# An LSTM on one core: the last three steps' recurrent product in two column halves

**Profiler page.** One profiled execution on the slowest core, in us unless ns is written; L12 is line 12 of the kernel. 1 busy time (PEld: TensorE's weight loads), 2 busy tenths in 40 slices (PEclk: granted clock), 3 DMA queues, 4 the chain that ended last, 5 costly groups with the idle time before them and its releaser, 6 DMA issues.

```text
span 700.2 us, 30368 instructions
## 1 busy us (share of the span) xinstructions
PE 692.3 (99%) x12301; PEld 322.8 (46%) x12301; DVE 504.5 (72%) x1865; ACT 325.5 (46%) x860; POOL 13.6 (2%) x40
## 2 busy tenths in 40 slices
PE   9999999999999999999999999999999999999996
PEld 2333444444444444444444444444444444444443
DVE  3789877767777777677777777777767777777664
ACT  4867444444444443444544444444444344444442
POOL 0000000000000000000000000000000000000000
PEclk9999999999999999999999999999999999999999
DMA  9701111011111011111001111101111101111100
GB/s 328 248 21 43 48 47 24 23 44 45 45 45 33 23 34 45 45 45 40 24 26 45 45 45 45 29 23 38 45 45 45 38 22 30 45 30 30 30 15 17
DMA packets 56869, 33.91 MB, mean 48 GB/s; under 512 B 6417, under 2 KB 55697, under 8 KB 55953
## 3 DMA queue, kind: packets, MB, share of 16 engines
q1 hardware_dynamic: 56464, 33.48, 17.4%
q10 hardware_dynamic: 386, 0.17, 0.1%
HBM read 25.24 MB, written 8.39 MB: 48 GB/s over the span
## 4 chain that ended last, share of the span: by engine, by line
PE 92%; DVE 3%; DMA 3%; SPq 1%; ACT 1%; issue 0%; DVEq 0%
PE gates L655 45%; PE gates L662 44%; DMA wh_raw<-in_L_cond_Wh_dram 3%; PE gates L676 3%; DVE wh_part L423 1%; ACT tc L344 0%; ACT if_act L335 0%; SPq L209 0%; DVE fc L545 0%; DVE ig L547 0%; SPq L236 0%; SPq L241 0%; DVE c L551 0%; SPq L243 0%; DVE h_full L559 0%
## 5 line engine op out<-in xcount | busy, mean ns | idle before, releaser
L655 PE MATMUL gates<-wx_part,x_part 128*32 128x512 f16 x5952 | 342.7, 379 | 0.0
L662 PE MATMUL gates<-wh_part,hT 128*32 128x512 f16 x5760 | 332.0, 379 | 0.7 <-DVE hT L571 0.4
L655 PEld LDWEIGHTS gates<-wx_part,x_part 128*32 128x32 f16 x5952 | 160.0, 97 | 164.0 <-issue 4.3
L662 PEld LDWEIGHTS gates<-wh_part,hT 128*32 128x32 f16 x5760 | 145.4, 97 | 167.5 <-DVE hT L571 36.7
L335 ACT ACTIVATE if_act<-gates,unscale 128x256 f32<-128x256 f32 x128 | 60.7, 474 | 329.5 <-PE gates L662 317.8
L545 DVE TENSOR_TENSOR fc<-if_act,c 128x128 f32<-128x128 f32 x128 | 37.5, 293 | 123.3 <-ACT if_act L335 123.2
L567 DVE SCALAR_TENSOR_TENSOR h_part<-tc,h_scale,o_act 128x64 f16<-128x64 f32 x240 | 63.8, 266 | 30.9 <-ACT tc L344 30.7
L324 ACT ACTIVATE gates<-bias_units,seed_scale 128x512 f32<-128x512 f32 x124 | 83.3, 672 | 0.0
L344 ACT ACTIVATE tc<-c 128x64 f32<-128x64 f32 x256 | 59.8, 311 | 30.9 <-DVE c L551 30.9
L571 DVE STREAM_TRANSPOSE hT<-h_part 128x64 f16<-128x64 f16 x240 | 58.9, 245 | 8.3
L339 ACT ACTIVATE o_act<-gates,unscale 128x128 f32<-128x128 f32 x128 | 62.8, 491 | 0.0
(11 more groups left out here) (67 smaller groups left out, 189.9 us busy)
## 6 DMA issues: line engine op xcount, KB each, us to landing
x_res<-in_x_dram SPq DMA_DIRECT2D x128, 64.0 KB, 1.9
x_raw<-in_x_dram SPq DMA_DIRECT2D x126, 64.0 KB, 2.0
out_dram<-out_buf SPq DMA_DIRECT2D x124, 64.0 KB, 1.6
wx_raw<-in_L_cond_Wx_dram SPq DMA_DIRECT2D x4, 1024.0 KB, 8.0
wh_raw<-in_L_cond_Wh_dram SPq DMA_DIRECT2D x3, 1024.0 KB, 13.9
wh_raw<-in_L_cond_Wh_dram SPq DMA_DIRECT2D x2, 512.0 KB, 18.0
out_dram<-out_buf SPq DMA_DIRECT2D x4, 48.0 KB, 1.6
x_raw<-in_x_dram ACTq DMA_DIRECT2D x2, 64.0 KB, 1.9
```

Source lines behind the costliest of these rows:

```text
L655: last = nc.tensor.matmul(gates[Q * j:Q * j + Q, s % PB, :], x_part[:, a, s % CH, m, :], unit_block(wx_part, b, m, j), start=False, stop=F ...
L662: last = nc.tensor.matmul(gates[Q * j:Q * j + Q, s % PB, :], hT[:, s % 2, a, m, :], unit_block(wh_part, b, m, j), start=False, stop=stop, ...
```

**Starting point.**

| quantity | value |
|---|---|
| time, median of 3 runs (lowest to highest) | 703.18 us (702.13 to 703.23) |
| time of the profiled execution | 701.94 us |
| its span, first to last instruction | 700.2 us |
| TensorE, busy | 692.3 us (99%) |
| VectorE, busy | 504.5 us (72%) |
| ScalarE, busy | 325.5 us (46%) |
| granted TensorE clock, mean | 1.000 |
| recurrent matmul, 128x512 f16, x5760 | 332.0 us busy, mean 379 ns of one |
| weight load for it, 128x32 f16, x5760 | 145.4 us busy, mean 97 ns of one |

**Task.**

```python
xW = jnp.einsum('ntd,dg->ntg', x, Wx) + b          # x: 32 x 128 x 512, Wx: 512 x 2048
def step(carry, xw_t):
    prev_h, prev_c = carry
    a = xw_t + prev_h @ Wh                         # Wh: 512 x 2048
    i = jax.nn.sigmoid(a[:, :Hdim])
    f = jax.nn.sigmoid(a[:, Hdim:2 * Hdim])
    o = jax.nn.sigmoid(a[:, 2 * Hdim:3 * Hdim])
    g = jnp.tanh(a[:, 3 * Hdim:])
    next_c = f * prev_c + i * g
    next_h = o * jnp.tanh(next_c)
    return ((next_h, next_c), next_h)
return x + jnp.swapaxes(hs, 0, 1)
```

**Modification.** The recurrent product of steps 125 to 127 is made in two halves of 256 columns, each half with half-width matmuls: e = 0 is i and f, e = 1 is o and g. The half of i and f goes to a bank of its own, to which ScalarE copies the seeded input product (`move_if`). Both halves of the high part of h run first, then the low part for i and f with a signal, then the low part for o and g with the usual signal. Sigmoid of i and f waits for the first of the two signals. The number of warm-up rounds goes from 10 to 9 at step 0; at the end it is one matmul that opens a new bank and 8 rounds. The wait for the step's scales, in every fourth step, stands ahead of the wait for the gates.

```diff
@@ -24,7 +24,8 @@
 WARM_START = 3
 MAX_SEED_EXP = 60
 WH_SHARE = 1536
-WARM_END = 10
+WARM_END = 9
+EARLY = 3
 HI, LO = 0, 1
 MID = 10
 W_MID = 14
@@ -48,6 +49,7 @@
     NCH = T // CH
     LAST = T // BODY - 1
     LOOPS = (T - AHEAD) // PB
+    assert T - 1 - PB * LOOPS == EARLY
     assert B == Q and D == H and J == 4 and G == 4 and T % BODY == 0
 
     x_units = x.rearrange("b (n t) (j c) -> n j b t c", t=CH, j=J)
@@ -117,7 +119,7 @@
         zeros = sb("zeros", [P, GC], F16)
         spare = sb("spare", [P, 3], F32)
 
-        gates = ctx.enter_context(nc.psum_tensor("gates", [P, PB + 2, GC], F32))
+        gates = ctx.enter_context(nc.psum_tensor("gates", [P, PB + 3, GC], F32))
 
         wx_in = [sem(f"wx_in{m}") for m in range(M)]
         wh_in = [sem(f"wh_in{m}") for m in range(M - 1)]
@@ -162,6 +164,8 @@
         seeded = sem("seeded")
         x_done = sem("x_done")
         gates_done = sem("gates_done")
+        if_moved = sem("if_moved")
+        if_gates_done = sem("if_gates_done")
         if_ready = sem("if_ready")
         g_ready = sem("g_ready")
         o_ready = sem("o_ready")
@@ -182,6 +186,9 @@
         chunk_of = lambda i, k: 2 * i + k
         has_chunk = lambda i, k: not known(i) or chunk_of(i, k) < NCH
         has_step = lambda i, s: not known(i) or step_of(i, s) < T
+
+        def if_bank(s):
+            return (PB + 1, PB, 0)[s - T + EARLY]
 
         HALF = G * H // 2
 
@@ -324,16 +331,27 @@
                     act.activation(gates[:, s % PB, :], bias_units[:, :], ACT.Copy,
                                    scale=seed_scale[:, k % 2:k % 2 + 1]).then_inc(seeded, 1)
 
+            def move_if(now):
+                act.wait_ge(x_done, now + 1)
+                act.activation(gates[:, if_bank(now), 0:2 * P], gates[:, now % PB, 0:2 * P],
+                               ACT.Copy).then_inc(if_moved, 1)
+
             def step(i, s):
                 u, k, r = s % 2, s // CH, s % CH
                 now = step_of(i, s)
                 back = f32v(unscale[:, k % 2:k % 2 + 1])
                 bank = gates[:, s % PB, :]
-                act.wait_ge(gates_done, now + 1)
                 if r == 0:
                     act.wait_ge(step_scales_ready, chunk_of(i, k) + 1)
+                early = known(i) and now >= T - EARLY
+                if early:
+                    act.wait_ge(if_gates_done, now - T + EARLY + 1)
+                else:
+                    act.wait_ge(gates_done, now + 1)
                 act.activation(if_act[:, u, :, :].rearrange("p a c -> p (a c)"),
-                               bank[:, 0:2 * P], ACT.Sigmoid, scale=back).then_inc(if_ready, 1)
+                               gates[:, if_bank(now), 0:2 * P] if early else bank[:, 0:2 * P], ACT.Sigmoid, scale=back).then_inc(if_ready, 1)
+                if early:
+                    act.wait_ge(gates_done, now + 1)
                 act.activation(g_act[:, u, :], bank[:, 3 * P:4 * P], ACT.Tanh,
                                scale=back).then_inc(g_ready, 1)
                 act.activation(o_act[:, u, :].rearrange("p (a x) -> p x a", a=M),
@@ -344,6 +362,11 @@
                     act.activation(of_blocks(tc[:, u, :], f), of_units(c[:, u, :], f), ACT.Tanh)\
                        .then_inc(tc_ready, 1)
                 seed(i, s + PB)
+                if known(i) and now == T - EARLY - 1:
+                    move_if(T - 3)
+                    move_if(T - 2)
+                if known(i) and now == T - EARLY:
+                    move_if(T - 1)
                 if known(i) and now == 0:
                     weight_hi(wx_raw, wx_part, wx_scale, 2 * M - 1, wx_hi_ready)
                 if known(i) and now < 2:
@@ -693,6 +716,31 @@
                         last = h_full_product(s, m)
                 last.then_inc(gates_done, 1)
 
+            def h_half_product(now, a, b, m, e):
+                bank = if_bank(now) if e == 0 else now % PB
+                for j in range(J):
+                    last = nc.tensor.matmul(
+                        gates[Q * j:Q * j + Q, bank, GC // 2 * e:GC // 2 * e + GC // 2],
+                        hT[:, now % 2, a, m, :], unit_block(wh_part, b, m, j)[:, 2 * e:2 * e + 2, :],
+                        start=False, stop=a == LO and m == M - 1, skip_group_check=True)
+                return last
+
+            def recurrent_by_halves(now):
+                pe.wait_ge(if_moved, now - T + EARLY + 1)
+                for e in range(2):
+                    for f in range(PARTS):
+                        pe.wait_ge(hT_hi_ready, PARTS * now + f + 1)
+                        for b in (HI, LO):
+                            for m in range(MW * f, MW * f + MW):
+                                h_half_product(now, HI, b, m, e)
+                pe.wait_ge(hT_lo_ready, now - RAW + 1)
+                for m in range(M):
+                    last = h_half_product(now, LO, HI, m, 0)
+                last.then_inc(if_gates_done, 1)
+                for m in range(M):
+                    last = h_half_product(now, LO, HI, m, 1)
+                last.then_inc(gates_done, 1)
+
             def first_product(s):
                 pe.wait_ge(seeded, s + 1)
                 pe.wait_ge(x_lo_ready, s // PIECE + 1)
@@ -745,10 +793,10 @@
                 return nc.tensor.matmul(gates[:, n, :], zeros[:, 0:P], zeros[:, :], start=True, stop=False,
                                  skip_group_check=True)
 
-            def warm_in(count):
+            def warm_in(count, bank=PB + 1):
                 for r in range(count):
                     for j in range(J):
-                        nc.tensor.matmul(gates[Q * j:Q * j + Q, PB + 1, :], zeros[:, 0:Q], zeros[:, :],
+                        nc.tensor.matmul(gates[Q * j:Q * j + Q, bank, :], zeros[:, 0:Q], zeros[:, :],
                                          start=False, stop=False, skip_group_check=True)
 
             pe.wait_ge(zeros_ready, 1)
@@ -801,8 +849,9 @@
                 if now + AHEAD < T:
                     product(LOOPS, s + AHEAD)
                 else:
-                    warm_in(WARM_END)
-                recurrent(LOOPS, s + 1)
+                    open_bank(PB + 2)
+                    warm_in(WARM_END - 1, PB + 2)
+                recurrent_by_halves(now + 1)
 
 
 # ---- launch: one core; inputs and outputs as the reference has them ----
```

**After the run.** Run time stayed within half a per cent, down by 0.19%.

The changed kernel took 700.85 us (median of 22 runs, 700.39 to 703.87), the kernel before 702.50 us in 22 runs (701.62 to 704.66). The ratio is 0.9981 with a 95% interval of 0.9973 to 0.9989: faster by 0.8 to 1.9 us. It agrees with the means, 701.22 and 702.54 us, which are 1.32 us apart; the medians are 1.65 us apart. The two profiled executions have spans of 698.9 and 700.2 us, so they differ by 1.24 us, and where these 1.24 us lie can be read from them.

A forecast was written before the change was run, and what follows sets the result against it. TensorE was taken to be busy throughout the loop, and the last three steps to be bound by an uncovered chain of recurrent product, ScalarE and VectorE. The sum -1.1 + 0.3 = -0.8 us gave 702.4 us, range 701.4 to 703.7 us.

The forecast's parts named there:

- I count nothing for the earlier awaiting of the scales: In the loop, the input product fills the gap and TensorE is busy throughout, so moving this wait gains nothing.
- The halves of the columns in the last three steps: Sigmoid of i and f starts while the last 16 half-width matmuls run: -1.1 us for three steps, -0.8 with overheads.
- 0.38 were forecast: Last three steps: ig starts about 0.41 us after the product against 0.80, saving 0.38 us a step.
- the floor of 45 ns for a pair of load and matmul: Last three steps: 96 pairs would take 4.3 us, 1.5 us more a step, ending near 706.6 us; no chance of its own.
- The 0.1 us a step allowed for overheads: Last three steps: an estimate set against the gain, since no half-width f16 matmul stands in the trace.
- The shorter warm-up at the end fits, and one round less at step 0 costs nothing: Nine matmul groups for ten of 2.33 us fit the gap left; one round less at step 0 counted as nothing.

**Why the prediction was wrong.**

The prediction gave 702.4 us in a range of 701.4 to 703.7 us, 0.8 us less than the 703.18 us known then; the kernel took 700.85 us, beside 702.50 us for the kernel before in the same number of runs. The direction was right, and the ratio of 0.9981 lies within the 0.2% that was held likeliest, though its interval (0.9973 to 0.9989) reaches beyond; the time lies under the range. The main cause of the gain is the recurrent product by halves in the last three steps, 0.71 of the 1.24 us between the profiled executions. The second is the order of two waits on ScalarE, 0.50 us, which the prediction had put at nothing.

- **"I count nothing for the earlier awaiting of the scales": this step failed.** The change puts ScalarE's wait for a step's scales ahead of its wait for the gates. The argument for counting nothing was that TensorE is busy throughout in the loop. Its busy time says so, but the next recurrent product started only just in time, and in one step of eight 0.03 us late. In that step ScalarE's wait for the gates stood as an instruction of its own, and Sigmoid began 81 ns later than in the others (0.308 us against 0.227 us behind the next input product's first matmul). With the order of the two waits changed alone, the Sigmoid began at 0.226 us, the stretch from step 8 to the last input product went from 601.58 to 601.10 us, and the kernel took 701.64 us against 702.36 us. With the whole change except that order, this stretch took 601.62 us. The prediction named no way to the fast side.
- **The halves of the columns in the last three steps, forecast at -0.8 us: right, -0.79 us in the trace of the halves with the old order of ScalarE's waits, -0.71 us in the changed kernel** (from the start of the last input product to VectorE's end 18.32 us before, 17.53 and 17.61 us after). Sigmoid of i and f did start 0.44 us ahead of g, and ig, the product of i and g, moved from 0.76 to 0.40 us behind the start of the first activation after the whole product (before Sigmoid of i and f, now Tanh of g). That is 0.36 us a step where 0.38 were forecast, because the forecast took ig's start before from the chain of waits (685.52), while the timeline has 685.48. The product of 96 half matmuls took 2.80 us, so the floor of 45 ns for a pair of load and matmul, named as the strongest way to the slow side, isn't there: 96 weight loads went through in 2.55 us, 27 ns each.
- **The 0.1 us a step allowed for overheads: the size was right, but by luck, as the place was another.** It was put down to the doubled number of loads and matmuls; the product by halves was longer by only 0.03 us a step (2.85 us from first matmul to g's start, 689.24 less 686.39, against 2.82 from first matmul to Sigmoid's start before, 689.86 less 687.04). About 0.08 us came from the two waits at the head of the product on TensorE, of which the late one, for h, stood as an instruction of its own: with the wait for h put first the three steps took 0.24 us less, while one warm-up round less or an earlier copy of i and f changed next to nothing (17.59 us in both from the last input product to VectorE's end).
- **The shorter warm-up at the end fits, and one round less at step 0 costs nothing:** right. The first recurrent product behind it started at 31.95 us instead of 31.92.
- **The base.** The forecast started from the three runs known then, with a median of 703.18 us; over 22 runs the kernel before has 702.50 us. Of the 1.55 us between forecast and median, 0.68 come from there. The other 0.87 us are the gain, 1.65 us by the medians for a forecast of 0.8; the traces show 1.24 and the means 1.32 us, so some 0.4 us of it lie in the spread of the runs, and no cause for them is shown. From 702.50 us the same forecast would have been 701.7 us; with the order's 0.50 us counted on the old base it would have been 701.9 us. The measured time of 700.85 us lies below both.

By the traces the forecast of -0.8 us and the -0.50 us of the uncounted order make -1.3 us; they show -1.24 us, and the ratio gives -0.8 to -1.9 us.

**What to carry to other kernels.**

Where an instruction has two waits, write them so that the one that comes last is the one that the instruction itself carries, and look in the built program which that is, since the order in the source alone does not tell it. Here it was the one written last in the first step of a loop turn, the wait for the gates in either order in the fifth step, and the one written first in straight code (the steps outside the loop, each written out), on ScalarE and on TensorE. A busy share of 99% is no proof that an engine's next work is always ready in time: compare the lengths of like pieces in the chain of waits, step by step over a whole turn of the loop. When an engine starts late for no reason that the profile shows, count the waits at the head of that instruction before shortening what ran ahead of it.

**What the runs showed of the hardware.**

- A late wait that stood by itself ahead of the instruction cost 81 ns on ScalarE in the loop, and about 80 ns a step on TensorE. In straight code, the steps outside the loop, the same order of ScalarE's waits that helped in the loop did harm: in the kernel with the order of the waits alone, Sigmoid began 0.286 us behind the next input product's first matmul in the first of every four steps after the loop, against 0.226 us in the others, so 60 ns later. The wait that stands by itself is an instruction of 37 ns in the loop and of 17 ns in straight code, which is about the 21 ns between the two prices; on TensorE it takes 51 ns. The rest of each price was not taken apart, and why loop and straight code want opposite orders is not shown. The first row is from the kernel before, the second from the changed kernel (line, queue, operation and count, ns lowest/median/highest, first and last start in us):

```profile
L334 ACTq FUSED_REGOPS  x13: 37/37/37, 78.0 to 575.8; - x13
L350 ACTq EVENT_SEMAPHORE  x6: 17/17/17, 29.6 to 679.0; - x6
```

- That price is also in the changed kernel, in step 124, whose Sigmoid began 0.28 us behind that matmul (679.06 less 678.78). The halves with the old order of ScalarE's waits needed 17.53 us from the last input product to VectorE's end, the changed kernel 17.61.
- Weight loads and matmuls of float16 in four column tiles overlap at half width as well: in the changed kernel's last 23 us the profile's groups of instructions give 288 loads with 7.6 us busy and a mean of 96 ns, under 288 matmuls with 8.4 us busy:

```profile
L722 PE MATMUL gates<-wh_part,hT 128*32 128x256 f16 x288 | 8.4, 273 | 0.0
L722 PEld LDWEIGHTS gates<-wh_part,hT 128*32 128x32 f16 x288 | 7.6, 96 | 1.3 <-ACT gates L336 0.8 <-issue 0.4
```

The Trainium skill says, in "TensorE: Matmul & The Clock Gate", section "The mechanism", that a weight load overlaps with matmuls in flight only when the row group differs. All these loads fill the same 128 rows, in different column tiles, and they do overlap; here the measurement decides.
